# Deformable convolution: coordinates by DMA, hats without zero blocks, taps as two 64x64 matmuls, PE program unrolled over a pair of images

### What does this kernel compute?

```python
om = conv3x3(x, w_off) + b_off                  # 27 channels: 9 off_y, 9 off_x, 9 masks
mask = sigmoid(om[:, 18:])
py = off_y + row + ky;  px = off_x + col + kx   # a sampling point for each pixel and each of 9 taps
sampled = bilinear(x, py, px) * mask            # zero outside the image
out = einsum('bckhw,ock->bohw', sampled, w)     # 16 output channels
out = relu(batch_norm(out) * gamma + beta) + x
```

### What was edited?

- The coordinates are stored to DRAM as float32 in the order image, row, tap, column. A DMA with a broadcast source writes two rows of them to all 64 partitions of an image's half (4,608 bytes for each partition, 576 KB for both halves). Eight rows are held in four groups. The matmuls with `selb`, their PSUM banks and the splitting into three parts go.
- The hats are `wt[128, 2, 9, 64]` without the zero blocks: one activation of 128x576 for a row instead of two of 64x576. `Abs` works in place in SBUF, on 576 columns, instead of 640 from PSUM.
- Each tap is two matmuls: partitions 0 to 63 into output partitions 0 to 63, and 64 to 127 into 64 to 127.
- The next pair's image rows are made in rounds of 3, 3 and 2 for each eight rows, ahead of rows 0, 3 and 6, and copied out by three activations instead of eight.
- TensorE's program is written out for all 64 rows of a pair (before: a loop over 16 rows), so that the addresses in `img4` are constants.

```diff
-        px_dram = nc.dram_tensor("px_scratch", (B, 3, KK, HW), BF16, kind="Internal").ap()
+        px_dram = nc.dram_tensor("px_scratch", (B, H, KK, W), F32, kind="Internal").ap()
-        wt = cut2(2 * KK * P).rearrange("p (u k s) -> p u k s", u=2, k=KK)
+        wt = cut2(2 * KK * W).rearrange("p (u k s) -> p u k s", u=2, k=KK)
...
+            def load_px(g, y, line):
                 for h in range(2):
+                    sp.dma_start(px[W * h:W * (h + 1), line:line + GR, :].rearrange("p r a -> p (r a)"),
+                                 px_dram[bass.ds(g + h * PAIRS, 1), bass.ds(y, GR)].rearrange("b r k c -> b (r k c)").to_broadcast([W, GR * KK * W])
+                                 ).then_inc(px_in[line // GR], 16)
...
+                def chunk(g, c, rows, after):
+                    s = g * NCH + c
+                    if rows:
+                        sp.wait_ge(slot_ready, 3 * s + 2)
+                        load_rows(s + 1, g + 1, c, c % 2)
+                    if after is not None:
+                        for line in range(0, RPC, GR):
+                            sp.wait_ge(wt_ready, done(s * RPC + line + GR - 1))
+                            load_px(after[0], after[1] * RPC + line, line)
...
+            dve.wait_ge(px_done, done(NCH - 2))
             stage(0, 0)
+            dve.wait_ge(px_done, done(NCH - 1))
             stage(1, 1)
...
-                a.activation(ab[:, u, :].rearrange("p (b a) -> p b a", b=2), PS[:, 6:8, 0:PXA], ACT.Abs, bias=c_("negx")).then_inc(ab_ready, 1)
+                if line % GR == 0:
+                    act.wait_ge(px_in[line // GR], 32 * loads)
+                a.activation(px[:, line, :], px[:, line, :], ACT.Abs, bias=c_("negx")).then_inc(ab_ready, 1)
                 act.wait_ge(t_ready, free(n))
                 act.wait_ge(ab_ready, done(n))
-                for h in range(2):
-                    a.activation(wt[W * h:W * (h + 1), u, :, W * h:W * (h + 1)],
-                                 ab[W * h:W * (h + 1), u, 0:KK * W].rearrange("p (k c) -> p k c", k=KK), ACT.Relu, bias=1.0, scale=-1.0).then_inc(wt_ready, 1)
+                a.activation(wt[:, u].rearrange("p k s -> p (k s)"), px[:, line, :], ACT.Relu, bias=1.0, scale=-1.0).then_inc(wt_ready, 1)
...
+            def slot_round(q, b, u, bank):
+                pe.wait_ge(row_out, free(q))
+                for r in range(3 * b, 3 * b + ROUNDS[b]):
                     for h in range(2):
+                        at = KK * C * (r - 3 * b)
+                        ins = mm(PS[W * h:W * (h + 1), bank, at:at + KK * C], xrow[:, u, r, h, :], wsp[0:SPLITS * C, :])
+                ins.then_inc(slot_ready, 1)
-                mm(PS[:, 6, 0:PXA], selb[:, :], sx[:, 0:5, line, :])
-                mm(PS[:, 7, 0:PXB], selb[:, :], sx[:, 5:KK, line, :]).then_inc(bc_ready, 1)
...
+            def taps(n, u, rows_of):
                 for k in range(KK):
-                    ins = mm(PS[:, 3 * u + k // 3, 144 * (k % 3):144 * (k % 3 + 1)], wt[:, u, k, :],
-                             img4[:, k, bass.ds(y + k // 3 if band is None else band * NR + TOP, NR), :])
+                    for h in range(2):
+                        half = slice(W * h, W * (h + 1))
+                        ins = mm(PS[half, 3 * u + k // 3, 144 * (k % 3):144 * (k % 3 + 1)], wt[half, u, k, :], rows_of(k)[half])
                 ins.then_inc(t_ready, 1)
...
-                    chunks(chunk)
+                    for c in range(NCH):
+                        chunk(c, c % 2)
```

More of the change, by code:

```diff
@@ L39 @@
 SPLITS = 6
-PXA, PXB = 5 * W, 4 * W
+PXR = 8
+GR = 2
+ROUNDS = (3, 3, 2)
 _WCOLS = [("wq", C), ("wk", C), ("wv", C), ("po", C), ("sa", 1), ("woff", KK * OC), ("w", KK * C),
@@ L50 @@
           ("negx", 1), ("kxadd", 1), ("xg", CH), ("jrel", NR),
-          ("jabs", NBLK * NR), ("yabs", H * KK), ("wsel", 3)]
+          ("jabs", NBLK * NR), ("yabs", H * KK)]
 def _columns(spec):
@@ L127, in build @@
         woff = sb("woff", [P, 6, PAIRS * OC])
-        selb = sb("selb", [6, P], BF16)
+        selw = sb("selw", [P, 3])
         two = sb("two", [P, 2, 2 * CH])
@@ L166, in build @@
         z = sxf[:, 0:HW]
-        sx = sxf.bitcast(BF16)[0:6, :].rearrange("p (k r c) -> p k r c", k=KK, c=W)
+        px = sxf.rearrange("p (r a) -> p r a", r=PXR)
         aw = cut(H * KK * NR)
@@ L182, in build @@
         cut2(None)
-        wt = cut2(2 * KK * P).rearrange("p (u k s) -> p u k s", u=2, k=KK)
+        wt = cut2(2 * KK * W).rearrange("p (u k s) -> p u k s", u=2, k=KK)
         uu = cut2(4 * NA * C).rearrange("p (u o a) -> p u o a", u=4, o=C)
-        spl = osam[:, 0:3 * 2 * CH].bitcast(BF16).rearrange("p (u s k) -> p u s k", u=2, s=3)
-        rest = osam[0:PAIRS * OC, 3 * 2 * CH:4 * 2 * CH]
+        band_rows = uu[:, 2].rearrange("p o a -> p (o a)").rearrange("p (k a) -> p k a", k=KK)
         flat2 = uu.rearrange("p u o a -> p (u o a)")
@@ L270, in build @@
         act_turn = sem("act_turn")
-        px_in, px_ready, row_out, fold_ready = sem("px_in"), sem("px_ready"), sem("row_out"), sem("fold_ready")
+        px_in, row_out, fold_ready = [sem("px_in%d" % i) for i in range(PXR // GR)], sem("row_out"), sem("fold_ready")
         is_ready, im_ready, im_out = sem("is_ready"), sem("im_ready"), sem("im_out")
         ad_ready, aa_ready, ar_ready, aw_ready = sem("ad_ready"), sem("aa_ready"), sem("ar_ready"), sem("aw_ready")
-        bc_ready, ab_ready, wt_ready, t_ready = sem("bc_ready"), sem("ab_ready"), sem("wt_ready"), sem("t_ready")
+        ab_ready, wt_ready, t_ready = sem("ab_ready"), sem("wt_ready"), sem("t_ready")
         u_ready, os_ready = sem("u_ready"), sem("os_ready")
@@ L320, in _ @@
             sp.dma_start(cst[:, :], consts).then_inc(w_in, 16)
-            sp.dma_start(two[0:6, 0, 0:P], selc).then_inc(w_in, 16)
+            sp.dma_start(selw[:, :], selc).then_inc(w_in, 16)
             sp.dma_start(x0[:, 2 * CH:], flat_x[:, 2 * CH:]).then_inc(rest_in, 16)
@@ L340, in _ @@
                     n = i + u
-                    sp.wait_ge(lo_ready, done(n))
+                    sp.wait_ge(om_out, done(n, 2))
                     for b in range(B):
                         row, h = OC * (b % PAIRS) + KK, b // PAIRS
-                        sp.dma_start(px_dram[b, :, :, bass.ds(n * CH, CH)].rearrange("s k c -> k s c"),
-                                     spl[row:row + KK, u, :, h * CH:(h + 1) * CH]).then_inc(px_stored[u], 16)
+                        sp.dma_start(px_dram[b, bass.ds(n * RPC, RPC)].rearrange("r k c -> k r c"),
+                                     two[row:row + KK, u, h * CH:(h + 1) * CH].rearrange("p (r c) -> p r c", c=W)).then_inc(px_stored[u], 16)
                     sp.wait_ge(xlo_ready, done(n))
@@ L368, in load_ahead @@
             def load_ahead():
-                load_px(0, 0, 0)
+                for line in range(0, PXR, GR):
+                    load_px(0, line, line)
                 sp.wait_ge(im_ready, done(NCH - 2))
                 load_rows(0, 0, NCH - 1, 1)
-                load_px(1, 0, 1)
-                def passed(s):
-                    sp.wait_ge(bc_ready, done(s * RPC + RPC - 1))
+                def chunk(g, c, rows, after):
[7 more added lines that the diff above has]
+                            load_px(after[0], after[1] * RPC + line, line)
                 with sp.Fori(0, PAIRS - 1) as g:
                     for c in range(NCH):
[L378 to L386, removed]
-            def pass_px(p, g, band):
[L389 to L393, removed]
+                        chunk(g, c, True, (g, c + 1) if c < NCH - 1 else (g + 1, 0))
+                for c in range(NCH - 1):
+                    chunk(PAIRS - 1, c, False, (PAIRS - 1, c + 1))
+            def pass_px(p, g, band):
+                sp.wait_ge(wt_ready, p * H + LAST)
+                for line in range(0, PXR, GR):
+                    load_px(g, line, line)
+                with sp.Fori(0, NCH - 1) as c:
+                    for line in range(0, RPC, GR):
+                        sp.wait_ge(wt_ready, done(p * H + c * RPC + line + GR - 1))
+                        load_px(g, (c + 1) * RPC + line, line)
             branches(sp, load_ahead, pass_px)
@@ L467, in _ @@
                     n = i + u
[L468 to L471, removed]
                     pool.wait_ge(xhi_ready, done(n))
@@ L513, in tables_ahead @@
             def tables_ahead():
-                pool.wait_ge(zeros_ready, 3)
+                pool.wait_ge(zeros_ready, 2)
                 difference(0, 0, c_("jrel"))
@@ L768, in _ @@
             dve.wait_ge(wsp_step, 4)
-            v.tensor_scalar(wsp[:, :], hi, c_("wsel")[:, 0:1], None, ALU.mult).then_inc(wsp_step, 1)
+            v.tensor_scalar(wsp[:, :], hi, selw[:, 0:1], None, ALU.mult).then_inc(wsp_step, 1)
             for part, src in ((1, md), (2, lo)):
                 dve.wait_ge(wsp_step, 4 + part)
-                v.scalar_tensor_tensor(wsp[:, :], src, c_("wsel")[:, part:part + 1], wsp[:, :], ALU.mult, ALU.add).then_inc(wsp_step, 1)
```

(102 more changed lines are left out.)

28 lines of the change are left out of this document (7 added, 21 removed).

### What did one profiled run look like?

One profiled execution on the slowest core, in us unless ns is written; L12 is line 12 of the kernel. 1 busy time (PEld: TensorE's weight loads), 2 busy tenths in 40 slices (PEclk: granted clock), 3 DMA queues, 4 the chain that ended last, 5 costly groups with the idle time before them and its releaser, 6 DMA issues.

```text
span 1179.8 us, 26432 instructions
## 1 busy us (share of the span) xinstructions
PE 1079.9 (92%) x7562; PEld 824.4 (70%) x7562; DVE 864.1 (73%) x1037; ACT 810.5 (69%) x1496; POOL 551.9 (47%) x432
## 2 busy tenths in 40 slices
PE   4778888789996799999999999999999999999983
PEld 2435555433445688888878888878888888888873
DVE  2379999843436377777777777777777778888885
ACT  1347767511122688888878888888888888888865
POOL 1028788342232144555555445544554455555540
PEclk9689999999998899999999999999999999999996
DMA  3000000043211100000000000000000000000001
GB/s 121 0 1 1 0 0 0 1 92 82 57 45 43 18 10 12 14 10 9 12 15 12 9 10 14 11 11 11 15 11 9 10 10 3 4 4 2 2 3 71
DMA packets 53391, 22.51 MB, mean 19 GB/s; under 512 B 44750, under 2 KB 51412, under 8 KB 53076
## 3 DMA queue, kind: packets, MB, share of 16 engines
q1 hardware_dynamic: 52924, 21.46, 7.5%
q10 hardware_dynamic: 408, 0.25, 0.1%
HBM read 10.25 MB, written 7.01 MB: 15 GB/s over the span
## 4 chain that ended last, share of the span: by engine, by line
PE 80%; DVE 10%; issue 6%; ACT 1%; DMA 1%; DVEq 1%; POOL 1%; ACTq 0%; POOLq 0%
PE PS L1157 79%; DVE region L672 2%; DVE region L628 2%; DMA bcol<-in_boff 1%; DVE region L632 1%; DVE region L647 1%; DVE region L634 1%; PE PS L1227 1%; DVE region L617 1%; DVE region L629 1%; PE PS L1425 0%; DVE region L785 0%; DVE two L880 0%; DVE region L614 0%; ACT region L1151 0%
## 5 line engine op out<-in xcount | busy, mean ns | idle before, releaser
L1157 PE MATMUL PS<-region 128*128 (+4 forms) x5504 | 717.0, 294 | 17.7 <-POOL region L436 7.3
L1157 PEld LDWEIGHTS PS<-region 128*128 128x128 f32 (+1 forms) x5504 | 629.6, 182 | 109.6 <-issue 78.8
L821 DVE TENSOR_TENSOR region<-PS,region 128x1296 f32<-128x1296 f32 x256 | 386.0, 1508 | 163.5 <-PE PS L1157 163.4
L525 POOL TENSOR_TENSOR region<-region 128x576 f32<-128x576 f32 x256 | 307.5, 1201 | 363.6 <-DVE region L821 363.6
L1077 ACT ACTIVATE region<-x 64x576 f32<-64x576 f32 x512 | 349.1, 682 | 30.2 <-ACT x L1073 0.8
L1073 ACT ACTIVATE x<-PS,cst 128x640 f32<-128x640 f32 x256 | 202.3, 790 | 89.1 <-PE PS L1157 88.9
L833 DVE TENSOR_REDUCE region<-region 128x720 f32 (+1 forms) x256 | 228.6, 893 | 2.8 <-POOL region L525 2.8
L1157 PE MATMUL PS<-region,selb 6*128 6x320 bf16 (+1 forms) x512 | 106.5, 287 | 0.0
L1157 PE MATMUL PS<-region,woff 128*108 (+3 forms) x192 | 88.6, 605 | 0.8 <-DVE xp L750 0.8
L431 POOL TENSOR_TENSOR region<-region,cst 128x1024 f32<-128x1024 f32 x32 | 61.6, 1926 | 49.8 <-ACT region L953 25.3
L672 DVE SCALAR_TENSOR_TENSOR region<-region,wr (+4 forms) x57 | 73.9, 1297 | 0.1
(11 more groups left out here) (136 smaller groups left out, 802.4 us busy)
## 6 DMA issues: line engine op xcount, KB each, us to landing
two<-xr_scratch SPq DMA_DIRECT2D x300, 16.0 KB, 1.7
xr_scratch<-region SPq DMA_DIRECT2D x8, 384.0 KB
region<-xp SPq DMA_DIRECT2D x10, 264.0 KB, 4.4
out<-region SPq DMA_DIRECT2D x4, 512.0 KB, 3.0
px_scratch<-region SPq DMA_DIRECT2D x64, 27.0 KB
region<-px_scratch SPq DMA_DIRECT2D x64, 27.0 KB
region<-xp SPq DMA_DIRECT2D x6, 280.5 KB, 4.5
x<-in_x SPq DMA_DIRECT2D x1, 1536.0 KB, 10.7
```

The costliest lines, as they stand in the source:

```text
L525: pool.tensor_tensor(uu[:, r % 4, :, 0:FOLD], uu[:, r % 4, :, 0:FOLD], uu[:, r % 4, :, NA - FOLD:NA], ALU.add).then_inc(fold_ready, 1)
L821: v.tensor_tensor(uu[:, u4].rearrange("p o (b a) -> p b o a", b=3), PS[:, 3 * u:3 * u + 3, 0:432].rearrange("p b (a o) -> p b o a", o=C), ...
L1157: return nc.tensor.matmul(o, l, r, start=start, stop=stop)
```

### How long did it take before?

| what | value |
|---|---|
| time, median of 3 runs | 1183.15 us (1178.95 to 1183.35) |
| profiled execution, its own time / its span | 1181.56 us / 1179.8 us |
| PE busy / PE weight loads | 1079.9 us (92%) / 824.4 us (70%) |
| DVE / ACT / POOL busy | 864.1 (73%) / 810.5 (69%) / 551.9 (47%) us |
| chain that ended last | PE 80%, DVE 10%, issue 6% |
| last preparation of the image rows, before the row steps | ends at about 395 us |
| PE is less than fully busy again | from the slice 1140 to 1150 us on |
| DMA in 700 to 710 us | share 0.04, 9 GB/s |
| DMA in 265 to 275 us (copies of 264 to 280 KB within SBUF) | share 0.76, 178 GB/s |
| granted PE clock in 500 to 510, 700 to 710 and 1100 to 1110 us | 1.00 |

### What happened to the run time?

Run time went down by 12.2%.

| | before | after |
|---|---|---|
| time, median of 4 runs each | 1181.05 us (1178.94 to 1183.35) | 1036.53 us (1035.80 to 1037.83) |
| ratio, 95% interval | | 0.8777 (0.8753 to 0.8802) |
| span of the profiled execution | 1179.8 us | 1034.2 us |
| span's start to the first product of VectorE | 405.9 us | 393.9 us |
| first to last product (256 rows) | 740.7 us | 606.7 us |

The kernel is 144.5 us faster. Of the 145.6 us between the spans, 134.0 us come from the row steps and 12.0 us from the part before them; the end is 0.3 us longer.

The account below looks back on a forecast made before the run. TensorE was taken to set the pace of the row steps, with VectorE close behind. Steps of 2.52 instead of 2.93 us save 105 us, preparation perhaps 3; forecast 1078 us, 8 times in 10 between 1050 and 1135.

Parts of the forecast that it names:

- TensorE setting the pace of the rows: Row steps: TensorE paces each 2.93 us step, and the change takes the coordinate matmuls off it.
- the halves overlap: Row steps, taps: half-size matmuls in turn on the two diagonal blocks overlap, as pairs at 53 ns each did before.
- the size of the row step: Row steps: 2.52 us each instead of 2.93, over 256 steps 105 us less.
- 2.3 for the taps: Row steps, TensorE: the taps as 36 half-size records keep about 2.3 us a row.
- 0.15 for the image rounds: Row steps, TensorE: making the image rows in rounds adds about 0.15 us a row on average.
- 0.07 for friction between TensorE and VectorE: Row steps: two balanced engines, at 2.45 and 2.40 us, hinder each other, giving a 2.52 us step.
- VectorE's 2.40 us as a floor: Row steps: VectorE, next in line behind TensorE, needs 1.508 + 0.893 = 2.40 us for a row.
- The base: Row steps of the kernel before: 256 steps at 2.93 us, 750 us of the span.
- The part before the row steps: Preparation: splitting only the image, no longer the coordinates, shortens it by perhaps 3 us.
- The broadcast loads: Row steps, DMA: 576 KB for two steps, about 117 GB/s, should fit, eight rows deep.
- The stalls of the longer program: DMA engines: fetching the much longer TensorE program shares them with the added traffic, a likely source of some stalls.
- The halves one after another: Row steps: without overlap 36 records at about 125 ns make 4.5 us a step, about 1590 us; chance of slower 0.10.

### Why the direction was right and the size was not

**The main cause.** The forecast was 1078 us, with a range of 1050 to 1135; the kernel took 1036.5 us. Its direction rested on TensorE setting the pace of the rows and losing the two coordinate matmuls of each row, and that was right. With them alone put back into the changed kernel it took 1148.3 us instead of 1036.5: 112 of the 145 us (109 when each is set against the kernel before in its own series). They cost 0.48 us a row where nothing else interrupts the taps (2.70 against 2.22 us), of which 0.34 us are their own stretch and the rest is that they break the stream of float32 matmuls.

**What the rest came from.** With the coordinate matmuls back and the taps as whole 128x128 matmuls too, the kernel took 1160.1 us, 22.6 us less than the kernel before in the same series (1182.7 us). Of these, some 10 us lie ahead of the row steps (its first product is at 395.5 us, before at 405.9), where the splitting of the coordinates has gone, and 11 us in them (729.9 against 740.7 us from first to last product). In the last pair its step is that of the kernel before, 2.75 us; the gain lies in the three pairs that make image rows, which now come in three rounds instead of eight single rows. No run changed the rounds alone.

**What the halves and the written-out program gave.** The halves gave nothing that could be measured: with whole taps the changed kernel took 1037.4 us against 1036.5. The forecast that the halves overlap was right: with nine matmuls on one half followed by nine on the other a row step took 6.84 us at the lower clock, against about 4.4 us in turn, an estimate of twice the 2.21 us at the higher. But the overlap only restores what one whole matmul does. Where the coordinate matmuls break the stream in each row, halves save 0.05 us a row (1148.3 against 1160.1 us); in an unbroken stream the two kinds are at most 0.02 us apart. The program written out made the kernel slower: with whole taps, the loop took 1032.1 us, 5.3 us less.

**The step that failed** is the size of the row step. It was forecast at 2.52 us: 2.3 for the taps, 0.15 for the image rounds and 0.07 for friction between TensorE and VectorE, with VectorE's 2.40 us as a floor close below. It was 2.38 us on average, which the trace divides into 2.22 us for a row in an unbroken stream, 0.11 us for the rounds and 0.05 us for the three turns from pair to pair. Three figures were too large:
- VectorE was given 2.40 us for a row, the sum of two mean durations. Its pace is 2.22 us. The trace of the kernel before already showed the sum starting 1.43 us (416.13 - 414.70) after the product, whose length is 1.51:

```profile
414.70 1.51 DVE L821 TENSOR_TENSOR region<-PS,region 128x1296 f32<-128x1296 f32 x1 [0.61 <-PE PS L1157]
416.13 0.89 DVE L833 TENSOR_REDUCE region<-region 128x720 f32 x1
```

- The taps were put at about 2.3 us, a figure with no sum behind it. In the kernel before, 2.40 us pass from their start to the next matmul; in an unbroken stream they are 2.20 to 2.21 us (seen with VectorE's sum cut from 45 to 27 columns, where VectorE waits for the taps in each row). The gain of an unbroken stream, on top of the coordinate matmuls' own stretch, was not in the forecast.
- The 0.07 us of friction didn't occur: over the last 60 products VectorE had 0.9 us of idle time in all.

The base was a little too high as well: the forecast charged 2.93 us to each of the 256 steps of the kernel before, while their average was 2.90, as the last pair takes 2.75. In all, the row steps gave 134 us instead of the 105 forecast: 29 of the 41 us between forecast and measurement.

The image rounds were sized about right: they lengthen three steps in eight by 0.3 to 0.5 us, 0.13 to 0.15 us on average in the pairs that have them.

**The part before the row steps** was put at 3 us and gave 12. The chain through the coordinates' split (ScalarE's copy, GpSimd's subtraction of 2.13 us, VectorE's cast of 3.22 us and subtraction of 1.22 us) stood in series behind the last offsets and ahead of VectorE's preparation of the image rows. TensorE began the image stage at 373.16 us before, at 363.85 us after: 9.3 of the 12 us.

**What was feared.** The broadcast loads, 288 KB each, landed in 4.5 us at the median, and ScalarE didn't wait for them. The stalls of the longer program did come, at the turns to the next pair: 7.6 us from product to product at the first against 4.6 in the kernel before. The written-out program costs about 5 us in all, as the loop shows, where the forecast's terms (1183 - 105 - 3 = 1075) leave 3 us unnamed. The halves one after another, the way to a slower kernel, didn't come about.

### What carries over to other kernels?

- Small matmuls between the large ones on the engine that sets the pace cost more than their own stretch (here 0.48 us for 0.34): data that only has to be spread over partitions belongs on a DMA with a broadcast source, when that has room, as here with 288 KB a row.
- Read the pace of an engine from start to start in a stretch where it didn't wait, not from the sum of mean durations: here 2.22 us against 2.39 for VectorE.
- When one change carries several parts, run it with each taken out. Of the parts here the halves gave nothing, and the program written out for them took 5 us.

### What did the runs show of the hardware?

- Two 64x64 float32 matmuls on the diagonal, issued in turn, take together about what one 128x128 block-diagonal matmul of the same 144 columns takes: 2.36 against 2.41 us a row for nine taps when coordinate matmuls stand between the rows, and at most 0.02 us apart when nothing does.
- In the one execution with the same matmuls issued nine and nine, the granted clock was 0.50 through 1860 us of row steps, with TensorE busy in all windows looked at; issued in turn, they had it at 1.00. A second cause of the low clock is not excluded.
- Standstills of TensorE of 3.22, 3.29 and 3.63 us at a turn of the program were followed by a fall of the clock from 1.00 to 0.50 for about one row. Standstills of 1.64 us (taps as whole 128x128 matmuls, second turn) and of 0.79 us (the same with the program in a loop) were not: the clock was 1.00 in the windows behind them.
- VectorE started an operation before the reported end of the one in front: 1.41 us after the start of a product reported as 1.50, and 0.81 us after that of a sum reported as 0.89.
